# Routed experts' bias in a feature row of the first weights, and expert weights prepared inside the first global loop

**Profiler page.** One profiled execution on the slowest core, in us unless ns is written; L12 is line 12 of the kernel. 1 busy time (PEld: TensorE's weight loads), 2 busy tenths in 40 slices (PEclk: granted clock), 3 DMA queues, 4 the chain that ended last, 5 costly groups with the idle time before them and its releaser, 6 DMA issues.

```text
span 1901.8 us, 41290 instructions
## 1 busy us (share of the span) xinstructions
PE 1708.4 (90%) x13574; PEld 1100.6 (58%) x13574; DVE 1105.0 (58%) x4381; ACT 1303.2 (69%) x2521; POOL 542.3 (29%) x548
## 2 busy tenths in 40 slices
PE   0689999999999999999999999999999999998652
PEld 0265656657575656657575656666565656566441
DVE  3454565656566666657566665657475666636531
ACT  1557677777787777777777777777777777775420
POOL 0201223224042424223041424233141424230354
PEclk9989999999999999999999999999999999999766
DMA  6101010101111110101111110101001110101212
GB/s 181 38 12 44 28 50 23 56 22 32 39 30 54 29 50 28 56 21 34 36 30 51 29 52 26 55 22 50 25 27 48 29 54 19 55 22 51 66 31 19
DMA packets 119025, 77.18 MB, mean 41 GB/s; under 512 B 18001, under 2 KB 111642, under 8 KB 118810
## 3 DMA queue, kind: packets, MB, share of 16 engines
q1 hardware_dynamic: 103722, 55.58, 10.2%
q0 software_dynamic: 15104, 18.97, 3.9%
HBM read 40.89 MB, written 35.73 MB: 40 GB/s over the span
## 4 chain that ended last, share of the span: by engine, by line
PE 77%; ACT 10%; issue 5%; DVE 3%; POOL 2%; DMA 1%; SPq 1%; POOLq 0%; ACTq 0%; DVEq 0%
PE bank L1504 11%; PE bank L1435 10%; PE bank L1455 10%; PE bank L1488 7%; PE bank L1484 5%; ACT probs L651 4%; PE bank L1468 4%; PE bank L1526 3%; PE bank L1605 3%; PE bank L1432 3%; PE bank L1445 2%; PE bank L1540 2%; PE bank L1631 2%; PE bank L1618 2%; PE bank L1553 2%
## 5 line engine op out<-in xcount | busy, mean ns | idle before, releaser
L651 ACT ACTIVATE probs<-bank,lift 128x512 f32<-128x512 f32 (+2 forms) x1024 | 589.1, 637 | 141.6 <-PE bank L1488 138.2
L565 POOL TENSOR_TENSOR small<-small,consts 128x4 f32<-128x4 f32 x64 | 65.6, 1025 | 1001.3 <-DVE small L943 438.0
L1455 PE MATMUL bank<-w,hid 128*128 x1920 | 256.1, 280 | 0.3 <-DVE acc L1120 0.3
L1455 PEld LDWEIGHTS bank<-w,hid 128*128 128x128 f32 x1920 | 231.9, 193 | 33.7 <-issue 33.7
L1435 PE MATMUL bank<-xsT_hi,w_parts 128*128 128x128 f16 x1920 | 215.3, 222 | 0.2
L677 ACT ACTIVATE hid<-bank 128x512 f32<-128x512 f32 x240 | 141.1, 601 | 99.9 <-PE bank L1435 99.7
L1435 PEld LDWEIGHTS bank<-xsT_hi,w_parts 128*128 x1920 | 171.2, 97 | 41.9 <-issue 2.6
L1435 PE MATMUL bank<-xsT_lo,w_parts 128*128 128x128 f16 x960 | 190.2, 220 | 0.0
L1504 PE MATMUL bank<-probs,V_g 128*32 128x512 f32 x1280 | 171.3, 607 | 0.0
L1484 PE MATMUL bank<-masks,ident 128*128 128x384 f16 (+2 forms) x640 | 165.0, 340 | 5.7 <-ACT probs L651 3.5
L574 POOL DMA_INDIRECT xs_d<-xn,slotn x128 | 141.7, 1107 | 44.4 <-issue 44.4
(11 more groups left out here) (250 smaller groups left out, 3345.1 us busy)
## 6 DMA issues: line engine op xcount, KB each, us to landing
xs<-xs_d SPq DMA_DIRECT2D x16, 960.0 KB, 5.5
y_d<-yo SPq DMA_DIRECT2D x48, 256.0 KB
x<-x_dram SPq DMA_DIRECT2D x16, 256.0 KB, 2.9
xn_d<-xn SPq DMA_DIRECT2D x16, 256.0 KB, 2.8
out_dram<-out_sb SPq DMA_DIRECT2D x16, 256.0 KB, 2.3
y_d<-yo SPq DMA_DIRECT2D x16, 192.0 KB
hid<-in_L_ffn_w_dram SPq DMA_DIRECT2D x1, 2048.0 KB
xs_d<-xn,slotn POOLq DMA_INDIRECT x128
```

The source lines that it names most:

```text
L651: evac.inc(nc.scalar.activation(probs[:, unit % (3 * KVH), 0:n], b[:, 0:n], ACT.Exp, bias=lift[:, 0:1], scale=ATT_SCALE))
L1455: ins = nc.tensor.matmul(ybank[:, k * P:(k + 1) * P], hid[:, hid_slot(n), c * P:(c + 1) * P], w2[:, bass.ds(at[n] * HC + c * P, P)], start ...
```

**Old kernel.**

| what | before |
|---|---|
| time, median of 3 runs (lowest to highest) | 1907.33 us (1902.8 to 1907.66) |
| time of the profiled execution, and its span | 1903.75 us, 1901.8 us |
| TensorE (PE) busy | 1708.4 us, 90% of the span |
| ScalarE (ACT) busy | 1303.2 us, 69% |
| VectorE (DVE) busy | 1105.0 us, 58% |
| GpSimd (POOL) busy | 542.3 us, 29% |
| mean granted clock of TensorE, of its full speed | 0.974 |

**Computes.**

```python
def _layernorm(x, axis=-1, eps=1e-05):
    m = jnp.mean(x, axis=axis, keepdims=True)
    v = jnp.var(x, axis=axis, keepdims=True)
    return (x - m) / jnp.sqrt(v + eps)
...
# _L0_ffn_ref: E, K, HID = (8, 2, 512), DIM = 128
xf = x.reshape(-1, DIM)
logits = xf @ gate_w + gate_b
top_w, top_i = jax.lax.top_k(logits, K)
gw = jax.nn.softmax(top_w, axis=-1).astype(xf.dtype)
combine = (gw[:, :, None] * jax.nn.one_hot(top_i, E, dtype=xf.dtype)).sum(axis=1)
for e in range(E):
    h = jax.nn.gelu(xf @ w1[e] + b1[e], approximate=False)
    out = out + combine[:, e:e + 1] * (h @ w2[e] + b2[e])
shared = jax.nn.gelu(xf @ ws1 + bs1, approximate=False) @ ws2 + bs2
```

**Patch.** The first feature of each routed token is set to 1.0 after the tokens are loaded (GpSimd, `xs_ones`). Since the features sum to zero, the first is minus the sum of the others, and x @ w equals the sum over the other 127 features of x[d] * (w[d] - w[0]). So row 0 of the routed experts' weights becomes the bias, and from each other row the expert's row 0 is taken away (`spread_first_rows`); the bias product falls away, and the first product of each chunk starts its own accumulation. The loads are split in two: 19 for which all engines wait, and 10 of the experts behind them, among them row 0 of each expert copied to 127 partitions. The conversion of the expert weights to f16 parts moves from the setup to the first global loop: VectorE at units 8 and 16, ScalarE at unit 12. Some clearing of tiles falls away, and the load of layer 1's table is issued ahead of the last store of results.

```diff
-FIRST_LOADS, SECOND_LOADS, EXPERT_LOADS = 28, 3, 4
+FIRST_LOADS, FFN_LOADS, SECOND_LOADS, EXPERT_LOADS = 19, 10, 3, 4
...
-LN_STEPS, SETUP_A, SETUP_B = 14, 13, 34
+LN_STEPS, SETUP_A, SETUP_B, SETUP_C = 14, 13, 25, 27
...
@@ SyncE: loads
-            load(w1[:, 0:E * HID].rearrange("p (e h) -> p e h", e=E), a["L0_ffn_w1"].rearrange("e d h -> d e h"))
-            load(w1[:, E * HID:(E + 1) * HID], a["L0_ffn_ws1"])
-            for row in (0, 32):
-                load(stage_b[row:row + HC, :].rearrange("c (e p) -> c e p", p=P), a["L0_ffn_b1"].rearrange("e (c p) -> c e p", p=P))
-            load(bs1[:, :], a["L0_ffn_bs1"].rearrange("(c p) -> p c", p=P))
-            load(xs_d[:, :], a["zero_rows"][0:NT * P, :])
...
             load(l1_raw[:, 0, :], a["L1_attn_w_q"])
             load(l1_raw[:, 1, :], a["L1_attn_w_k"])
             load(l1_raw[:, 2, :], a["L1_attn_w_v"])
             load(router[:, :], a["L1_ffn_router_w"].rearrange("e d -> d e"))
             load(router_b[:, :], a["L1_ffn_router_b"].partition_broadcast(P))
+            by_expert = lambda z: z[:, 0:E * HID].rearrange("p (e h) -> p e h", e=E)
+            load(by_expert(w1)[1:P], a["L0_ffn_w1"][:, 1:P, :].rearrange("e d h -> d e h"), ffn_in)
+            load(by_expert(w1)[0:1], a["L0_ffn_b1"].rearrange("(o e) h -> o e h", o=1), ffn_in)
+            load(by_expert(w1_parts)[1:P], a["L0_ffn_w1"][:, 0, :].partition_broadcast(P - 1), ffn_in)
+            load(w1_parts[0:1, 0:E * HID], a["zero_rows"][0:E * HID // D, :].rearrange("(o a) d -> o (a d)", o=1), ffn_in)
+            load(w1[:, E * HID:(E + 1) * HID], a["L0_ffn_ws1"], ffn_in)
+            load(bs1[:, :], a["L0_ffn_bs1"].rearrange("(c p) -> p c", p=P), ffn_in)
+            load(xs_d[:, :], a["zero_rows"][0:NT * P, :], ffn_in)
...
@@ SyncE: pipeline
                 if has(k):
                     store_y(k, 0)
+                if k == seqs + 1:
+                    sp.wait_ge(l_scattered.sem, l_scattered.per * seqs)
+                    sp.dma_start(table[:, :, :], slot_d.rearrange("(c p) w -> p c w", p=P)).then_inc(table_in, 16)
                 if has(k - 2):
                     sp.wait_ge(l_out.sem, l_out.at(k - 2, 1))
                     out_stored.inc(sp.dma_start(out_by_seq[k - 2], out_sb[:, :, :]), 16)
             whole_counts()
 
-            sp.wait_ge(l_scattered.sem, l_scattered.per * seqs)
-            sp.dma_start(table[:, :, :], slot_d.rearrange("(c p) w -> p c w", p=P)).then_inc(table_in, 16)
@@ GpSimd
             def scatter_tokens(s):
                 pool.wait_ge(g_slots.sem, g_slots.at(s, 1))
-                if s:
+                if s == 0:
+                    pool.wait_ge(ffn_in, FFN_LOADS * 16)
+                else:
                     pool.wait_ge(xs_loaded.sem, xs_loaded.at(s, 0))
...
                 if has(k):
                     scatter_tokens(k)
+                    pool.wait_ge(xs_loaded.sem, xs_loaded.at(k, 16))
+                    xs_ones.inc(nc.gpsimd.memset(xs[:, :, 0:1], 1.0))
                 if has(k + 1):
                     power(k + 1, ln_pow_in, ln_pow_out, 1, small[:, RSTD, :], small[:, VE, :])
@@ ScalarE
             act.wait_ge(weights_in, FIRST_LOADS * 16)
-            nc.scalar.activation(w1_hi, w1, ACT.Copy, scale=W1_SCALE).then_inc(setup_act, 1)
...
+                    if s == 0 and i == 12:
+                        act.wait_ge(setup_dve, SETUP_B + 1)
+                        nc.scalar.activation(w1_hi, w1, ACT.Copy, scale=W1_SCALE).then_inc(setup_act, 1)
@@ VectorE: setup
-            v.wait_ge(setup_act, 1)
-            setup(nc.vector.scalar_tensor_tensor(w1_lo, w1, W1_SCALE, w1_hi, ALU.mult, ALU.subtract))
-            setup(nc.vector.memset(bias[:, :], 0.0))
-            setup(nc.vector.tensor_scalar(bias[0:HC, :], stage_b[0:HC, :], W1_SCALE, None, ALU.mult))
-            setup(nc.vector.tensor_scalar(bias[32:32 + HC, :], stage_b[32:32 + HC, :], W1_SCALE, None, ALU.mult))
-            setup(nc.vector.scalar_tensor_tensor(bias[32:32 + HC, :], stage_b[32:32 + HC, :], W1_SCALE, bias[32:32 + HC, :], ALU.mult, ALU.subtract))
-            setup(nc.vector.tensor_copy(delta[:, :].rearrange("p (c n) -> p c n", n=P), const("delta").unsqueeze(2).to_broadcast([P, HC, P])))
-            setup(nc.vector.memset(xs[:, :, :], 0.0))
-            setup(nc.vector.memset(ids[:, :], 0))
-            setup(nc.vector.memset(slotn[:, :, :], 0))
...
+            def spread_first_rows():
+
+                v.wait_ge(ffn_in, FFN_LOADS * 16)
+                setup(nc.vector.tensor_tensor(w1[:, 0:E * HID], w1[:, 0:E * HID], w1_parts[:, 0:E * HID], ALU.subtract))
+
+            def setup_experts():
+
+                v.wait_ge(setup_act, 1)
+                setup(nc.vector.scalar_tensor_tensor(w1_lo, w1, W1_SCALE, w1_hi, ALU.mult, ALU.subtract))
+                assert step[0] == SETUP_C
...
+                    if s == 0 and i == 8:
+                        spread_first_rows()
+                    if s == 0 and i == 16:
+                        setup_experts()
@@ TensorE
             def turn_tiles(s, g):
                 b = take("tiles", s, g)
-                pe.wait_ge(xs_loaded.sem, xs_loaded.at(s, 16))
+                pe.wait_ge(xs_ones.sem, xs_ones.at(s, 1))
...
-                nc.tensor.matmul(b[:, :], bias[:, bass.ds(at[n], P)], delta[:, :], start=True, stop=False)
                 for c in range(HC):
                     for w, xh in ((w1_hi, xsT_hi), (w1_lo, xsT_hi), (w1_hi, xsT_lo)):
                         ins = nc.tensor.matmul(b[:, c * P:(c + 1) * P], w[:, bass.ds(at[n] * HC + c * P, P)], xh[:, g % 2, k * P:(k + 1) * P],
-                                               start=False, stop=(xh is xsT_lo and c == HC - 1))
+                                               start=(w is w1_hi and xh is xsT_hi), stop=(xh is xsT_lo))
...
                     load_ids(s)
+                    if s == 0:
+                        pe.wait_ge(setup_dve, SETUP_C)
                     hidden_shared(s, 0)
...
                 if s == 0:
+                    pe.wait_ge(ffn_in, FFN_LOADS * 16)
                     pe.wait_ge(w2_in, SECOND_LOADS * 16)
```

More of the change, by code:

```diff
@@ L218, in program @@
         bs1 = sb("bs1", [P, HC])
-        bias = sb("bias", [P, E * P], F16)
-        delta = sb("delta", [P, HID], F16)
         b2 = sb("b2", [E + 1, D])
@@ L335, in program @@
         xgT = xx[:, :, :].rearrange("p t d -> p (t d)").rearrange("p (k n) -> p k n", k=2)
-        stage_b = rot[:, :, :, :].rearrange("p a b n -> p (a b n)")[:, 0:E * P]
         flat = lambda k: hid[:, k * HC:(k + 1) * HC, :].rearrange("p c n -> p (c n)")
@@ L383, in program @@
         weights_in = sem("weights_in")
+        ffn_in = sem("ffn_in")
         w2_in = sem("w2_in")
@@ L428, in program @@
         xs_loaded = Signal("xs_loaded", 16)
+        xs_ones = Signal("xs_ones", 1)
         xsT_sb = Signal("xsT_sb", 4)
@@ L488, in _ @@
             load(gate_b[:, :], a["L0_ffn_gate_b"].partition_broadcast(P))
-            load(w1[:, 0:E * HID].rearrange("p (e h) -> p e h", e=E), a["L0_ffn_w1"].rearrange("e d h -> d e h"))
-            load(w1[:, E * HID:(E + 1) * HID], a["L0_ffn_ws1"])
-            for row in (0, 32):
-                load(stage_b[row:row + HC, :].rearrange("c (e p) -> c e p", p=P), a["L0_ffn_b1"].rearrange("e (c p) -> c e p", p=P))
-            load(bs1[:, :], a["L0_ffn_bs1"].rearrange("(c p) -> p c", p=P))
-            load(xs_d[:, :], a["zero_rows"][0:NT * P, :])
-            load(b2[0:E, :], a["L0_ffn_b2"])
-            load(b2[E:E + 1, :], a["L0_ffn_bs2"].rearrange("(o d) -> o d", o=1))
-            load(slot_d.rearrange("(c p) w -> p c w", p=P), a["shape_constants"][:, CONST["dump"][0]:CONST["dump"][1]].rearrange("p (c w) -> p c w", w=2))
             load(l1_raw[:, 0, :], a["L1_attn_w_q"])
@@ L502, in _ @@
             load(router_b[:, :], a["L1_ffn_router_b"].partition_broadcast(P))
+            by_expert = lambda z: z[:, 0:E * HID].rearrange("p (e h) -> p e h", e=E)
[6 more added lines that the diff above has]
+            load(xs_d[:, :], a["zero_rows"][0:NT * P, :], ffn_in)
+            load(b2[0:E, :], a["L0_ffn_b2"], ffn_in)
+            load(b2[E:E + 1, :], a["L0_ffn_bs2"].rearrange("(o d) -> o d", o=1), ffn_in)
+            load(slot_d.rearrange("(c p) w -> p c w", p=P), a["shape_constants"][:, CONST["dump"][0]:CONST["dump"][1]].rearrange("p (c w) -> p c w", w=2), ffn_in)
             w2_at = lambda e, n: w2[:, e * HID:(e + n) * HID].rearrange("p (k d) -> p k d", d=D)
```

**Estimate beforehand.** TensorE was taken as the limit, busy 97.46 of 100 us between 400 and 500 us. Gains of 46 us (bias product), 17 us (setup) and 1 us (end) summed to 64 us, so 1843 us, range 1826 to 1863.

**After the run.** Change in run time: +4.8%.

The changed kernel takes 1996.96 us (median of 4 runs, 1995.09 to 1999.29), the kernel before 1905.07 us beside it; the ratio is 1.0484, 95% interval 1.0459 to 1.0508. The change made the kernel slower by 92 us, where 64 us less had been forecast.

A forecast was written before the change was run, and what follows sets the result against it.

The forecast's parts named there:

- the ten loads behind the first 19 were taken as free: Serial setup: layer 1 weights take the expert load's place, moving the start forward by 6.2 to 13.8 us; 10 us taken.
- where it has time: First global loop: VectorE's two passes over the expert weights fit in its free time; no cost was given.
- The setup: Serial setup: 10 us from an earlier start, 11.2 us of VectorE work gone, 4.04 us of ScalarE conversion returning; net 17 us.
- the 13.8 us held possible: Serial setup: the engines' start moves forward by up to 13.8 us without the 7.60 us stall at the layer 1 weights.
- The bias product: TensorE's routed tiles: 240 products at 0.22 us, 52.8 us, leave TensorE; 46 us counted as gain.
- the rest of the gain to be lost to ScalarE and VectorE: Routed tiles: some of the 52.8 us comes back as TensorE waits for ScalarE and VectorE, leaving 46 us.
- The end: End of the kernel: the table load moves ahead of one store, given 1 us.
- The risk that was named: GpSimd's wait for gathered tokens delays TensorE's transposes, 5 us in each of 16 sequences: 80 us, 1923 us; slower's chance 0.02.

**Why the prediction was wrong.**

**The main cause, which the prediction did not see.** The change loads the routed experts' weights without row 0, so over 127 partitions, and copies row 0 of each expert to the same 127 partitions. Each of these two loads, 2032 KB, ran at 25 GB/s and took about 80 us, where the loads of the kernel before, over 128 partitions, reached some 400 GB/s. VectorE stood still for 137.3 us in the first global loop, and TensorE, which needed a copy queued behind VectorE's pass, for 139.2 us. With each load cut into one of 112 and one of 15 partitions, with the same bytes and order, the kernel took 1858.7 us in place of 1996.96 us (below: with the loads mended). One load of 127 partitions put into the kernel before cost 80.2 us by itself (1988.84 us beside 1908.62 us).

**The step that failed: the ten loads behind the first 19 were taken as free.** The prediction counted how far the start moves forward when the expert loads go to the back, gave these loads no length of their own, and let VectorE's two passes over the expert weights fall "where it has time". In its place the runs showed a wait: VectorE's first pass stood 137.3 us for these loads, two of which took about 80 us each, one behind the other. The old trace has a load over 128 partitions, and no row for one over 127 (`[1:P]` in the diff), so no row of it prices this load.

**The setup: right in its sum, with two errors that cancel.** The prediction took 10 us for the earlier start, 11.2 us for VectorE's work that leaves the setup, and gave back 4.04 us for ScalarE's conversion, 17 us net. With the loads mended, the first routed tile came 18.4 us earlier than before (86.7 us in place of 105.1 us). The parts differ: the start moved by 14.6 us (27.22 to 12.67 us), more than the 10 us taken and than the 13.8 us held possible. In return the stretch up to that tile gave back 7.4 us (14.6 + 11.2 - 18.4), not 4.04 us. That the sum came out is luck. The trace points to GpSimd: its eight scatters of the first sequence, which the load of the first tiles waits for, took 17.8 us (53.76 to 71.55 us) in place of 10.1 us (78.17 to 88.31 us), while VectorE's two long passes ran (last section). No run took the passes away, so this cause is argued and not shown.

**The bias product: mis-sized by half.** The prediction took the 0.22 us from the start of one bias product to the next product as its price, 240 times, 52.8 us, and counted 46 us of it. Taken alone from the kernel before, the product gave 24.8 us between the spans of the profiled executions (29.6 us between the medians, 24 to 34 us by the interval). The routed products take their weights from addresses in registers. Each chunk of three has two address computations (FUSED_REGOPS), whose starts are at least 0.124 us apart; where these have not run ahead, a chunk takes 0.25 us, not 0.17 us. The long product had one address computation for 0.22 us of work, and let those of the products behind it run ahead (in the old trace two fall between 612.94 us, where one starts, and 613.16 us, where the next product starts). With the product alone left out, 53% of the chunk distances were slow (over 0.21 us) in place of 27%, and the tiles took 28.7 us more over the run: that is the half of the 52.8 us that did not come out. Fixed addresses, with the loads mended, left 0.8% of them slow and brought the time from 1858.7 to 1805.38 us, so addresses from registers cost that kernel 53.3 us. The prediction expected the rest of the gain to be lost to ScalarE and VectorE; it was lost inside TensorE's own queue, where the busy share, 97%, does not show it. The old trace did show it, in the 27% of chunks that were slow already.

**The end: right in direction, too small.** 1 us was given for the table load ahead of the last store. With the loads mended, the part after the last routed tile was 5.0 us shorter. The old kernel issued the table's load 0.4 us behind that store (1824.08 and 1823.66 us), which itself waits for results; now it is issued 7.0 us ahead of the store (1775.35 and 1782.35 us).

**The risk that was named did not occur.** The strongest counter-case was that GpSimd waits for the gathered tokens before it writes the ones, and so holds back TensorE's transposes, at 5 us in each of 16 sequences. The loop from the first to the last routed tile became shorter, 1619.0 to 1599.1 us, and the memset of the ones takes 0.12 us. TensorE's transposes stood idle for it once in the changed kernel, for 1.5 us. The right sum, with the loads as they are: 137.3 us of stall, less 16.7 us in the setup, 19.9 us in the loop and 6.3 us at the end, is the 94.4 us between the two profiled spans. With the loads mended, the same change is worth 49.9 us (1908.62 to 1858.7 us; 45.0 us between the profiled spans). That time would lie inside the forecast range of 1826 to 1863 us, at its slow end and with the bias product at half its price, so it does not make the sum right.

**What to carry to other kernels.**

Look at the partition count of every load that a diff touches: leaving out one of 128 partitions changed the rate from about 400 to 25 GB/s, and with loads of 112 and 15 partitions the DMA moved up to 352 GB/s and the kernel gained 138.3 us. A long issue in the DMA queue's rows, or the load named as a releaser of a wait on several, need not be the slow one; look at the load in front of it and at the GB/s of the stretch. Before a product is priced by the time to the next one, see whether its followers wait for addresses: what hides another wait gives back less than it takes.

**What the runs showed of the hardware that was not expected.**

- A load of 2032 KB over 127 partitions moved 25 GB/s, and SyncE's next issue stood for 79.43 us behind it; behind the same load cut into 112 and 15 partitions the next issue took 0.23 us.
- TensorE's products with weights at register addresses (f16, 128 columns) fell to 0.25 us for three where their address computations (two for three products, at least 0.124 us apart) had not run ahead, against 0.17 us with fixed addresses.
- Three of GpSimd's scatter instructions took 4.5 to 5.6 us in place of 0.97 us while VectorE ran a long pass with two inputs. With the loads mended, VectorE's passes at 54.50 us (4.42 us) and 63.20 us (4.96 us) fall on these two:

```profile
55.27 4.51 POOL L580 DMA_INDIRECT xs_d<-xn,slotn  x1 [0.30 <-issue]
60.08 0.97 POOL L580 DMA_INDIRECT xs_d<-xn,slotn  x1 [0.30 <-issue]
...
63.92 5.08 POOL L580 DMA_INDIRECT xs_d<-xn,slotn  x1 [0.30 <-issue]
```

They end at 59.78 and 69.00 us, just behind VectorE's passes (58.92 and 68.16 us), and the one between them takes 0.97 us. In the changed kernel a scatter of 5.58 us (from 200.19 us) ends at 205.77 us, behind VectorE's pass of 199.97 to 204.93 us. That the passes held them is read from this timing alone. The Trainium skill, in "GPSIMD Engine Reference" (section "1. Specifications"), says that GpSimd shares its SBUF interfaces with VectorE and contends with VectorE instructions that have two SBUF inputs; these rows agree, since both passes read two tiles of SBUF.
